# Transposing the hidden activations by DMA, and moving one rounding addition to GpSimd, in a hybrid block on eight cores

## The diff under test

The products of TensorE that turn h, and ScalarE's two copies of the result out of PSUM, go. The sync engine's queue turns each of h's two fp16 parts with a DMA transpose of 128 x 768, from SBUF to SBUF, and y's products are issued one step later, right behind the transposes of x. The first rounding step (adding the constant to t) goes from VectorE to GpSimd, at the head of its step. The constant, which was |t| times a factor on ScalarE with the maximum taken on VectorE, is now made in two ScalarE passes over the 960 columns, a square and a sum with a bias, stored as bf16; the second rounding step on VectorE becomes a plain subtraction. VectorE makes the inverse scales early in its step, ScalarE makes the constant at the end of the same step and no longer at the start of the next, the state-space normalisation goes a step later, the small negation on GpSimd is folded into another operation, and most of the idle products are taken out.

```diff
-    GATE_IDLE = {1: 18, 2: 7, 10: 6, 12: 12, 13: 9, 14: 10, 19: 4, 20: 34, 21: 26, 22: 4, 24: 9, 25: 12}
-    NORM_IDLE = {16: 12, 17: 5, 18: 2}
-    FIRST_H_IDLE = {16: 3, 17: 3, 18: 10, 35: 7, 36: 7, 37: 7}
-    LAST_H_IDLE = {16: 5, 17: 5, 18: 3, 35: 3, 36: 4, 37: 3}
+    GATE_IDLE = {1: 18, 2: 7, 3: 6, 20: 18, 21: 10}
+    NORM_IDLE = {16: 12, 17: 12, 18: 12}
...
# sync
+        def turn_h(n):
+            slot, m = n + H_BEHIND, through(n) - 1
+            wait_some(sp, y_done, m - 1)
+            for side in range(2):
+                sp.wait_ge(parts_ready, 2 * slots_through(slot) - 1 + side)
+                sp.dma_start_transpose(hT_two[m % 2][:, side * HSIDE:(side + 1) * HSIDE],
+                                       parts[:, slot % 2, side, 0:HSIDE * P]).then_inc(hT_loaded[m % 2], 16)
...
# gpsimd, head of the step
+            if slot_live(k - 1):
+                past = slot_cols(k - 1)
+                pool.wait_ge(magic_ready, slots_through(k - 1))
+                wait_some(pool, rounded, slots_through(k - 2))
+                nc.gpsimd.tensor_tensor(total[:, past], magic[:, r, past], t_all[:, r, past], ALU.add).then_inc(summed, 1)
...
# tensor
-            x, h = k - 2, k - 5
+            x, h = k - 2, k - Y_BEHIND
...
                 transpose_x(x)
             if live(h):
-                wait_some(pe, hT_ready, 2 * through(h - 1))
-                transpose_h(h, 0, HT_FIRST)
+                hT_wait(pe, h)
+                wait_some(pe, y_added, through(h - 1))
+                ...                                    # y's 18 products, before: 17, at the end of the step
...
-            if live(h):
-                idle_products(nc, zeros, idle_ps, FIRST_H_IDLE.get(x, 0))
-                pe.wait_ge(hT_ready, 2 * through(h) - 1)
-                transpose_h(h, HT_FIRST, HC)
...
# scalar
-                nc.scalar.activation(hT_two[n % 2][:, 0:HT_FIRST], hT_ps, ACT.Identity).then_inc(hT_ready, 1)
-                nc.scalar.activation(magic[:, cols], t_all[:, 1 - p, cols], ACT.Abs, scale=MAGIC).then_inc(magic_ready, 1)
-                nc.scalar.activation(hT_two[n % 2][:, HT_FIRST:HC], hT_ps[:, 0:HC - HT_FIRST], ACT.Identity).then_inc(hT_ready, 1)
...
# scalar, behind silu
+                act.wait_ge(t_ready, slots_through(k))
+                nc.scalar.activation(bowl[:, cols], t_all[:, p, cols], ACT.Square, scale=BOWL_SLOPE).then_inc(bowl_ready, 1)
+                act.wait_ge(bowl_ready, slots_through(k))
+                wait_some(act, rounded, slots_through(k - 2))
+                nc.scalar.activation(magic[:, p, cols], bowl[:, cols], ACT.Identity, bias=bowl_floor).then_inc(magic_ready, 1)
...
# vector
-                nc.vector.scalar_tensor_tensor(total[:, past], magic[:, past], MAGIC, before[:, past],
-                                               ALU.max, ALU.add).then_inc(summed, 1)
...
-                nc.vector.scalar_tensor_tensor(on_grid[:, past], magic[:, past], MAGIC, total[:, past], ALU.max,
-                                               ALU.subtract).then_inc(rounded, 1)
+                nc.vector.tensor_tensor(on_grid[:, past], magic[:, r, past], total[:, past], ALU.subtract).then_inc(rounded, 1)
```

More of the change, by code:

```diff
@@ L24 @@
 NUDGE = 2.0 ** -22
+BOWL_SLOPE, BOWL_FLOOR = (2.0 ** 23 / 12) ** 0.5, 2.0 ** 24 / 3
 X_LIFT, W_LIFT, H_LIFT = 2.0 ** 10, 2.0 ** 7, 2.0 ** -9
@@ L171, in powers_on_tensor @@
                               start=True, stop=True).then_inc(self.unit_spread, 1)
-    LIFTED = 12
+    LIFTED = 13
     def lifts_on_vector(self, dve):
@@ L183, in lifts_on_vector @@
         nc.vector.memset(units[:, 4:5], LN_EPS * X_LIFT ** -2).then_inc(ready, 1)
-        dve.wait_ge(ready, 4)
+        nc.vector.memset(units[:, 5:6], BOWL_FLOOR).then_inc(ready, 1)
+        dve.wait_ge(ready, 5)
         nc.vector.reciprocal(inv_unit[:], unit[:]).then_inc(ready, 1)
         nc.vector.tensor_tensor(products[:, 0:1], unit[:, 0:1], unit[:, 1:2], ALU.mult).then_inc(ready, 1)
-        nc.vector.tensor_scalar(units[:, 0:1], unit[:, 0:1], 1.0 / (X_LIFT * W_LIFT), None, ALU.mult).then_inc(ready, 1)
-        dve.wait_ge(ready, 7)
-        nc.vector.tensor_scalar(units[:, 1:2], inv_unit[:, 0:1], -H_LIFT / (X_LIFT * W_LIFT), None, ALU.mult).then_inc(ready, 1)
+        nc.vector.tensor_scalar(units[:, 0:1], unit[:, 0:1], -1.0 / (X_LIFT * W_LIFT), None, ALU.mult).then_inc(ready, 1)
+        dve.wait_ge(ready, 8)
+        nc.vector.tensor_scalar(units[:, 1:2], inv_unit[:, 0:1], H_LIFT / (X_LIFT * W_LIFT), None, ALU.mult).then_inc(ready, 1)
         nc.vector.scalar_tensor_tensor(units[:, 2:3], products[:, 0:1], 1.0 / (H_LIFT * W_LIFT), unit[:, 2:3],
@@ L193, in lifts_on_vector @@
         nc.vector.tensor_scalar(self.lift[:], inv_unit[:], W_LIFT, None, ALU.mult).then_inc(ready, 1)
-        dve.wait_ge(ready, 11)
+        dve.wait_ge(ready, 12)
         nc.vector.tensor_scalar(self.floors[:, 0:IB], broadcast(products[:, 1:2], [P, IB]), H_LIFT * SCALE_FLOOR, None,
@@ L978, in feed_forwards_and_state_space @@
     W = inter + D
-    HC = 2 * inter // P
-    HT_FIRST = 8
+    HSIDE = -(-inter // P)
+    HC = 2 * HSIDE
     whole = inter // P
     rest = inter - whole * P
-    assert 2 * rest == P
+    assert 2 * rest == P and HSIDE * P <= W
     BANK = banks.shape[2]
@@ L1022, in feed_forwards_and_state_space @@
     row_sum, mean, squares = sb("row_sum", [P, 2]), sb("mean", [P, 2]), sb("squares", [P, 2])
-    rstd, shift, unused = sb("rstd", [P, 2]), sb("shift", [P, 2]), sb("unused", [P, 2, D])
+    shift, unused = sb("shift", [P, 2]), sb("unused", [P, 2, D])
     root = sb("root", [P, 2])
-    minus_half, eps = units[:, 3:4], units[:, 4:5]
-    t_all, magic, total = sb("t", [P, 2, W]), sb("magic", [P, W]), sb("total", [P, W])
+    minus_half, eps, bowl_floor = units[:, 3:4], units[:, 4:5], units[:, 5:6]
+    t_all, bowl, total = sb("t", [P, 2, W]), before.quantizer.t[:, 0, 0:W], sb("total", [P, W])
+    magic = sb("magic", [P, 2, W], BF16)
     on_grid = sb("on_grid", [P, W], F16)
@@ L1032, in feed_forwards_and_state_space @@
     xT = sb("xT", [P, 2, 2 * DC, P], F16)
-    hT_two = (sb("hT", [P, HC, P], F16),
+    hT_two = (sb("hT", [P, HC, P], F16)[:],
               before.quantizer.magic[:, 0:HC * P // 2].bitcast(F16).rearrange("p (c t) -> p c t", t=P))
@@ L1037, in feed_forwards_and_state_space @@
     gate_ps, up_ps = both_ps[:, 0:inter], both_ps[:, 3 * BANK - inter:3 * BANK]
-    hT_ps = banks[:, 7].bitcast(F16).rearrange("p (c t) -> p c t", t=P)
     y_ps = banks[:, 6, 0:D]
@@ L1069, in feed_forwards_and_state_space @@
     high_ready, split_ready = sem("high_ready"), sem("split_ready")
-    t_ready, magic_ready, summed, rounded, parts_ready = (
-        sem("t_ready"), sem("magic_ready"), sem("summed"), sem("rounded"), sem("parts_ready"))
+    t_ready, bowl_ready, magic_ready, summed, rounded, parts_ready = (
+        sem("t_ready"), sem("bowl_ready"), sem("magic_ready"), sem("summed"), sem("rounded"), sem("parts_ready"))
     xT_done, xT_ready = sem("xT_done"), sem("xT_ready")
     gate_done, up_done, silu_ready, h_ready = sem("gate_done"), sem("up_done"), sem("silu_ready"), sem("h_ready")
-    hT_done, hT_ready, y_done, y_added = sem("hT_done"), sem("hT_ready"), sem("y_done"), sem("y_added")
+    hT_loaded = [sem(f"hT_loaded{i}") for i in range(2)]
+    y_done, y_added = sem("y_done"), sem("y_added")
     stored = sem("stored")
@@ L1154, in half_cols, with hT_wait, store @@
         return HALF - (u % 2)
+    def hT_wait(eng, n):
+        m = through(n) - 1
+        eng.wait_ge(hT_loaded[m % 2], 2 * 16 * (m // 2 + 1))
     def sync(sp):
-        for j in range(tiles // STORE):
-            sp.wait_ge(y_added, tiles + j * STORE + STORE)
-            sp.dma_start(out_view[j], x_res[:, j * STORE:(j + 1) * STORE, :]).then_inc(stored, 16)
+        def turn_h(n):
[5 more added lines that the diff above has]
+                                       parts[:, slot % 2, side, 0:HSIDE * P]).then_inc(hT_loaded[m % 2], 16)
+        def store(n):
+            j, odd = divmod(tile_of(n), STORE)
+            if n >= tiles and odd == STORE - 1:
+                sp.wait_ge(y_added, tiles + j * STORE + STORE)
+                sp.dma_start(out_view[j], x_res[:, j * STORE:(j + 1) * STORE, :]).then_inc(stored, 16)
+        for k in range(span[0], span[1] + 1):
+            if live(k - H_BEHIND - 2):
+                turn_h(k - H_BEHIND - 2)
+            if live(k - Y_BEHIND):
+                store(k - Y_BEHIND)
         sp.wait_ge(stored, 16 * (tiles // STORE))
@@ L1174, in feed_forward @@
         def feed_forward(k):
-            p = k % 2
+            p, r = k % 2, 1 - k % 2
+            if slot_live(k - 1):
[3 more added lines that the diff above has]
+                nc.gpsimd.tensor_tensor(total[:, past], magic[:, r, past], t_all[:, r, past], ALU.add).then_inc(summed, 1)
             if slot_live(k):
@@ L1194, in feed_forward @@
                 wait_some(pool, norm_ready, through(n - 2))
```

(83 more changed lines are left out.)

## The computation

```python
x = x + gated_linear_attention(layernorm(x))   # x: 16 x 1024 x 256, fp32
x = x + ffn(layernorm(x))
x = x + selective_ssm(layernorm(x))
x = x + ffn(layernorm(x))

def fp4_quant_dequant(x):                      # blocks of 16 along the last dim
    scale = max(max(abs(xb)) / 6, 1e-12)
    idx = searchsorted([0.25, 0.75, 1.25, 1.75, 2.5, 3.5, 5.0], abs(xb / scale))
    return [0, 0.5, 1, 1.5, 2, 3, 4, 6][idx] * sign(xb) * scale

def ffn(x):                                    # w_gate, w_up: 704 x 256; w_down: 256 x 704
    gate, up = fp4_linear(x, w_gate), fp4_linear(x, w_up)   # both operands quantized
    return fp4_linear(silu(gate) * up, w_down)              # h = silu(gate) * up is quantized too
```

## Where the time went without the edit

| | |
|---|---|
| time, median of 3 runs | 456.08 us (453.69 to 456.46) |
| span of the profiled core | 446.2 us in the page, 446.4 us in the trace's answers |
| spans of the eight cores | 443.0 to 446.4 us, granted clock 0.938 to 0.958 |
| busy over the span | PE 372.6, DVE 364.6, ACT 277.7, POOL 201.7 us |
| busy in 210 to 240 us (first layer) | PE 28.43, DVE 27.62, ACT 25.26, POOL 19.99 us, granted clock 1.00 |
| busy in 390 to 420 us (second layer) | PE 29.03, DVE 27.27, ACT 18.80, POOL 12.43 us, granted clock 1.00 |
| x turned, copied out, first and last start | 144.7 and 420.8 us, 32 tiles and 3 empty slots |

### Profiler output for the unedited kernel

How to read it: one execution, slowest core, us unless ns; L and a number is a source line. 1 busy time by engine, 2 the same in 40 slices (tenths; PEclk the granted TensorE clock), 3 DMA queues, 4 the chain that set the end, 5 groups by cost and what they waited for, 6 DMA issues and landing times. The chain is left out here.

```text
span 446.2 us, 9272 instructions; the slowest of 8 cores (443.0 to 446.4 us)
## 1 busy us (share of the span) xinstructions
PE 372.6 (84%) x3339; PEld 249.1 (56%) x3339; DVE 364.6 (82%) x721; ACT 277.7 (62%) x602; POOL 201.7 (45%) x283
## 2 busy tenths in 40 slices
PE   0946787986566989999998999998798999999996
PEld 0532554745454556666655656656555666666664
DVE  1289889698868799999997997985899899999863
ACT  2322244454368678888889549768768867775541
POOL 3232426244335566877586423642235333553330
PEclk9967999799756899999999999999999999999999
DMA  5770000000000000000000000000000000000000
GB/s 112 172 224 2 0 3 1 3 1 3 2 0 0 2 1 1 1 2 0 3 1 1 1 1 1 1 1 1 1 1 2 24 25 3 24 25 25 24 26 24
DMA packets 9615, 8.33 MB, mean 19 GB/s; under 512 B 1873, under 2 KB 9314, under 8 KB 9570
## 3 DMA queue, kind: packets, MB, share of 16 engines
q1 hardware_dynamic: 9570, 7.74, 6.5%
HBM read 5.64 MB, written 2.10 MB: 17 GB/s over the span
## 5 line engine op out<-in xcount | busy, mean ns | idle before, releaser
L1181 POOL TENSOR_TENSOR f_t<-f_t,f_inverse 128x960 f32<-128x960 f32 (+2 forms) x38 | 60.5, 1592 | 85.9 <-DVE f_inverse L1611 85.7
L1243 PE MATMUL banks<-gateT,f_xT 128*128 128x192 f16 (+1 forms) x384 | 67.6, 322 | 13.1 <-ACT f_xT L1352 12.9
L1243 PE MATMUL banks<-upT,f_xT 128*128 128x512 f16 (+1 forms) x384 | 67.5, 315 | 0.0
L1243 PEld LDWEIGHTS banks<-gateT,f_xT 128*128 128x128 f16 x384 | 33.8, 100 | 41.4 <-ACT f_xT L1352 19.8
L1581 DVE SCALAR_TENSOR_TENSOR f_total<-f_magic,f_t 128x960 f32<-128x960 f32 (+2 forms) x38 | 39.3, 1034 | 19.7 <-ACT f_magic L1362 19.4
L1243 PEld LDWEIGHTS banks<-upT,f_xT 128*128 128x128 f16 x384 | 33.3, 99 | 16.9
L1554 DVE TENSOR_REDUCE f_scale<-f_t 128x60 f32<-128x960 f32 (+2 forms) x38 | 37.6, 990 | 4.1 <-ACT f_t L1393 1.5
L1596 DVE SCALAR_TENSOR_TENSOR f_on_grid<-f_magic,f_total 128x960 f16<-128x960 f32 (+2 forms) x38 | 37.9, 999 | 0.6
L1362 ACT ACTIVATE f_magic<-f_t 128x960 f32<-128x960 f32 (+2 forms) x38 | 33.2, 874 | 3.8 <-POOL f_t L1181 3.4
L1546 DVE SCALAR_TENSOR_TENSOR f_t<-banks,units,f_silu 128x704 f32<-128x704 f32 x32 | 28.1, 879 | 7.0 <-ACT f_silu L1381 6.9
L1352 ACT ACTIVATE f_xT<-banks 128x512 f16<-128x512 f16 x32 | 18.8, 589 | 23.1 <-PE banks L1237 23.0
(11 more groups left out here) (194 smaller groups left out, 910.7 us busy)
## 6 DMA issues: line engine op xcount, KB each, us to landing
x_res<-L_attn_a_x SPq DMA_DIRECT2D x4, 512.0 KB, 9.2
out<-x_res SPq DMA_DIRECT2D x8, 256.0 KB, 2.2
w_rows<-L_ffn_w_down SPq DMA_DIRECT2D x1, 704.0 KB, 12.4
w_rows<-L_ffn_w_gate SPq DMA_DIRECT2D x1, 640.0 KB, 11.9
w_rows<-L_ffn_w_up SPq DMA_DIRECT2D x1, 640.0 KB, 10.7
w_qkg<-L_attn_a_Wq SPq DMA_DIRECT2D x1, 128.0 KB, 3.8
w_qkg<-L_attn_a_Wk SPq DMA_DIRECT2D x1, 128.0 KB, 3.9
w_qkg<-L_attn_a_Wg SPq DMA_DIRECT2D x1, 128.0 KB, 3.9
```

The lines of the kernel that those rows point to most:

```text
L1181: nc.gpsimd.tensor_tensor(t, t, broadcast(inverse[:, blocks].unsqueeze(2), [P, count, QBLOCK]), ALU.mult).then_inc(t_ready, 1)
L1243: last = nc.tensor.matmul(out[:, first:end], xT[:, n % 2, c], w[:, side, wc, first:end], start=j == 0, stop=j == len(passes) - 1)
```

## Forecast, written ahead of the run

The prediction took TensorE and VectorE, both nearly full, to bound the kernel: 456 less 13 us (second layer) and 14 us (first layer), plus 4 us for the layer ends, gives 433 us, 8 times in 10 between 419 and 466.

## On the chip

New time over old: 1.093, so slower.

The changed kernel takes 497.88 us (median of 4 runs, 495.59 to 502.86) beside 456.27 us for the kernel before on the same chip: ratio 1.093, 95% interval 1.088 to 1.098. It is slower by 9%, where 433 us was forecast.

The account below looks back on a forecast made before the run.

Parts of the forecast that it names:

- VectorE loses the addition, 1.16 us, and keeps a subtraction priced like the one before: VectorE, each step: the addition of 1.16 us goes and the remaining subtraction costs the same as before.
- GpSimd takes the addition at 1.83 us: GpSimd, each step: gains an addition priced like its multiplication, 1.83 us, reaching about 5 us in second layer, 7 in first.
- One new ring, square, bias pass, addition, multiplication, 6.2 us: ScalarE and GpSimd: square 1.0, bias pass 1.0, addition 1.83, next multiplication 1.83, signals some 0.5, together 6.2 us.
- ScalarE stays near 6 us a step, from 6.3 (18.80 of 30 us): ScalarE: loses copies of 1.02 us and about 0.49 us, gains a pass of 1.00 us net, staying near 6 us.
- TensorE gives 1.0 us a step: TensorE, each step: losing the twelve overlapping transposes of h saves about 1.0 us.
- About 2 us given back at the end of each layer: End of each layer: the last tile waits for a DMA, costing about 2 us each.
- The DMA has about one step; if too slow, 486 us: DMA transposes: 384 KB a tile in 6.8 us; if slower, 9 us second-layer steps add 30 us; slower overall had 0.24.
- The clock may fall: Granted clock: a smaller risk that it falls where the idle products went; no size or own chance given.
- Sixteen steps of 7.12 us in the second layer: Second layer: each of 16 steps falls from 7.12 to about 6.3 us, saving 13 us.

## Review

### Why the prediction was wrong

The main cause of the 9% is that VectorE and GpSimd shut each other out: VectorE lost an addition of 39.3 us in all and was yet busy for 388.4 us, after 364.6. The change makes VectorE's reciprocal of the scales early, so that GpSimd's multiplication of 1.82 us no longer runs beside silu's product (from PSUM) and the block maximum (one input), where it cost nothing, but beside VectorE's subtraction, which has two inputs in SBUF. The subtraction takes 2.70 us in a late step of the second layer instead of 1.16. With only that reciprocal moved, the kernel before took 469.48 us beside 451.81 (ratio 1.035), and on core 0 its second layer grew from 121.8 to 134.8 us.

How much of the 9% this accounts for is shown in part only. The reciprocal alone gives 3.5%, the DMA transposes with the later y alone 1.4% (462.14 us beside 451.81). The rest appears only when the parts of the change come together, most of it in the first layer. There the change also puts GpSimd's feed-forward work ahead of the state-space statistics in its step, and the subtraction takes 2.02 us instead of 1.16, the scaling 1.25 instead of 0.21. The opposite test, the changed kernel with its reciprocal late again, was not run.

This agrees with the Trainium skill, SBUF — State Buffer, section "Who interferes with whom": a VectorE instruction with two SBUF inputs contends with a GpSimd instruction that reads SBUF, the port pair that they share is an exclusive lock, and a VectorE instruction with at most one SBUF input, outside the 2-port modes, does not contend. Here the subtraction starts 0.14 us behind the multiplication and takes 2.70 us, while the block maximum keeps its 1.15 us beside GpSimd's addition.

Point by point:

- **VectorE loses the addition, 1.16 us, and keeps a subtraction priced like the one before.** This is the step that failed. The addition went, but the subtraction grew by up to 1.55 us and the scaling from 0.21 to 0.72 us and more. With the addition gone VectorE should have been busy for about 5.3 us in a late step of the second layer (27.27 of 30 us before, less 1.16 a step); it was busy for 7.25 us of 7.35 (core 0), and that set the step instead of the 6.3 us forecast.
- **GpSimd takes the addition at 1.83 us.** It took 2.02 us in a late step. The price was near, but the account left out what it blocks. With the addition back on VectorE and all else kept, the kernel took 493.03 us beside 450.06 (ratio 1.095), no better: moving it was worth nothing either way. The sign stood in the trace of before: GpSimd's one-column shift takes 0.19 us alone at 373.13 and 1.18 us at 380.83, when it starts 0.02 us behind VectorE's addition.

```profile
373.13 0.19 POOL L1196 TENSOR_TENSOR f_shift<-f_mean,f_root 128x1 f32<-128x1 f32 x1
...
380.81 1.16 DVE L1581 SCALAR_TENSOR_TENSOR f_total<-f_magic,f_t 128x960 f32<-128x960 f32 x1 [0.44 <-ACT f_magic L1362]
380.83 1.18 POOL L1196 TENSOR_TENSOR f_shift<-f_mean,f_root 128x1 f32<-128x1 f32 x1
```

- **One new ring, square, bias pass, addition, multiplication, 6.2 us.** Its parts were near (0.99, 1.09, 2.02, 1.82 us), but it did not bind: in a late step the multiplication waited 0.72 us for VectorE's reciprocal. Another ring did slow the first layer, which the forecast did not see: the state-space copy-out on ScalarE now waits behind both passes of the constant, 8.6 us a step. With that copy-out moved ahead of silu these steps fell to 8.2 us, but the kernel took 487.25 us beside 450.06 (ratio 1.084), a gain about as large as the uncertainty, since VectorE was busy for 29.02 of 30 us with and without the ring.
- **ScalarE stays near 6 us a step, from 6.3 (18.80 of 30 us).** 18.80 of 30 us is 4.5 us of a step of 7.12; about 6 holds in the first layer (25.26 of 30). The slip cost nothing: ScalarE was busy for 32.21 us in the last seven steps, 4.6 us each.
- **TensorE gives 1.0 us a step.** It gave about half: with the DMA transposes and the later y alone it was busy for 6.36 us in a late step, after 6.88. It did not count either: that step fell only from 7.13 to 7.03 us, and the kernel took 462.14 us beside 451.81 (ratio 1.014).
- **About 2 us given back at the end of each layer.** The gap between the layers cost 5 to 7 us more than before. 5 us of that came with the transposes and the later y alone, and none of it went with the transposes left out, so it is not their latency. Behind the last tile it was about 3 us; with the transposes left out that stretch was 6.5 us shorter on the same core.
- **The DMA has about one step; if too slow, 486 us.** The estimate of 6.8 us for a tile was above the new step of 6.3, not under it; in fact a pair of transposes needs about 4.1 us. The time came out on that side all the same, for another reason: the kernel without them took 487.95 us beside 450.06 (ratio 1.084).
- **The clock may fall.** It did, and what it costs by itself was not tested. In the first layer core 0 ran its 8.6 us steps at a clock of 1.00, so the loss against 7.3 us needs no slow clock. Cores whose clock fell took 10.1 us for some of the same steps: core 3, at 0.84 over the layer, took 146.3 us for it, and core 0, at 0.89, 140.3. Putting the idle products back, which might have held the clock, was not tried.
- **Sixteen steps of 7.12 us in the second layer.** Only the last seven were that short; the first eight took 8.0 to 11.9 us.

What stays open: how the first layer's loss, 17 to 25 us core by core, divides. The reciprocal alone gave 4 to 8 us of it and the transposes with the later y between -1 and 4. The ring, the addition on GpSimd, GpSimd's new order and the clock share the rest; with the addition back on VectorE and the copy-out ahead of silu together, the layer took 133.6 to 136.2 us on the eight cores, where the changed kernel took 139.5 to 146.3 and the kernel before 120.9 to 123.0.

### What to carry to other kernels

When VectorE and GpSimd both run full steps, note for each GpSimd operation which VectorE operation runs beside it, and move nothing that changes those pairs without pricing them again: an operation that comes free beside a reduction or a PSUM reader can cost its whole length beside a two-input one. An operation that makes a value earlier is not harmless if it releases another engine earlier. A small copy that empties a bank shared with the next step belongs ahead of long passes in its engine's order; here that was worth 0.4 us in the steps that it bound.

### What the runs showed of the hardware

- The mutual exclusion works both ways and even for tiny operations: 60 block scales took 0.21 us alone and up to 1.94 us in the changed kernel; GpSimd's one-column operation went from 0.19 to 1.18 us.
- A blocked operation shows no wait: the time that it stands still is part of its own duration, so busy time rises although work was taken away. VectorE's went from 364.6 to 388.4 us with 39.3 us of addition gone.
- Two SBUF-to-SBUF DMA transposes of 128 x 768 fp16, 384 KB in all, stand on the queue for 2.5 us together, but that is their issuing. The second is issued about 1.2 us behind the first and each lands 2.9 us after its issue, so the pair is down after about 4.1 us, by this estimate 96 GB/s (384 KB over 4.1 us), on eight cores at once. With them left out, core 0's second layer took the same 134.0 us. The Trainium skill, Advanced Engine Details and Errata, section "X-Bar Transpose (TRN2)", expects 350 to 400 GB/s for transposes; these short ones, latency included, stay below a third of that.
